# A two-layer transformer kernel: another order of values product, norm transposes and projection at the end of layer 2's attention, and a narrower causal mask product

## The chip, the cores and the metric

The kernel runs on one NeuronCore of a Trainium2 chip. The metric is the device time of one execution in microseconds (us): the median over several runs. TensorE (PE in the profile) multiplies matrices, VectorE is DVE, ScalarE is ACT, GpSimd is POOL, SyncE is SP and issues nearly all transfers. A difference of 0.3% (2.2 us here) is about what a measurement of this kernel can tell from no change.

## What is computed

Input x has 4 sequences of 256 tokens with 256 features. Two layers, each with pre-norm attention and a pre-norm mixture of experts:

```python
x = L0_attn_x
x = x + _L0_attn_ref(_layernorm(x), ...)   # 16 heads of 16, 4 key/value groups, causal, biases, no output projection
x = x + _L0_ffn_ref(_layernorm(x), ...)    # 8 experts of 640, top 2 by sigmoid, and 2 shared experts
x = x + _L1_attn_ref(_layernorm(x), ...)   # the same heads; out @ Wo + bo
x = x + _L1_ffn_ref(_layernorm(x), ...)    # shared W1, W2, W3 of 896; per expert LoRA of rank 32, top 2 by softmax
```

The last part, cut:

```python
rw, sel = jax.lax.top_k(softmax(x @ Wg.T), 2);  rw = rw / rw.sum(-1)
for k in range(2):
    e = sel[:, k]
    x1 = x @ W1.T + lora(A1[e], B1[e]);  x3 = x @ W3.T + lora(A3[e], B3[e])
    x2 = silu(x1) * x3
    out = out + (x2 @ W2.T + lora(A2[e], B2[e], x2)) * rw[:, k:k + 1]
```

## The kernel before

The 1024 tokens are 8 tiles of 128 (`NT`), or 2 halves of 512 columns (`NC`, `cols(h)`). Nearly all products are of fp32r values split in a high and a low part (`high` on ScalarE, `low` on VectorE or GpSimd), so that one product is three matmuls (`three`, lines 1328 to 1330). Nothing is scheduled by a program: each engine has one hand-written list of instructions, and the engines are tied by semaphores alone. The order in an engine's list is the order of its work.

**Attention** (`attention`, run for layer 1 as l = 0 and layer 2 as l = 1) is a pipeline of 8 steps n, each for one sequence and two key/value groups. The heads stand in rows of 64: `rows_of` is rows 0 to 63 for slot 0 and rows 64 to 127 for slot 1, and every score matmul of slot 0 is followed by one of slot 1 in the other half of the rows, into another PSUM bank. A first set of scores (`scores_late`, 16 a layer, and `scores_early`, 8 a layer) gives VectorE the row maxima (line 903). Into these scores a causal mask is added by four more matmuls per set (lines 1444 and 1463): `rotated[:, c]` holds an identity, for c = 1 turned by 64 rows, and `causal[:, c]` the values 0 and -1e30. So for each c and slot, 64 queries get their mask over 128 keys. A second set of scores (lines 1492 to 1515) goes to ScalarE's exponentials (line 630), GpSimd zeroes the masked part of the result (lines 427 and 441, in `causal_zeros`), and `values` multiplies with the values (lines 1532, 1535). `values_to_tokens` turns the outcome (line 1544), and `finish` on VectorE divides by the sums (lines 931, 933).

**The end of layer 2's attention** already does work of the next part. After the tokens of the first two sequences are finished, TensorE turns them (`attended(0)`), multiplies by Wo (`project(0)`), VectorE adds the result to x and takes the norm's moments (`add_projected(0)`, `ln_moments(0)`). GpSimd makes 1/sqrt(var + eps) in two small instructions (`ln(3, (0,))`, lines 377, 380), VectorE applies the norm (`ln_norm(3, 0)`, line 859), TensorE turns the rows to features (`to_features(3, 0)`, line 1347, 8 transposes), ScalarE and VectorE split them (`xt_high`, `xt_low`, line 845). For the other half of the tokens the same comes after the last step: `attended(1)`, `project(1)`, `add_projected(1)`, `ln_moments(1)`, `ln(3, (1,))`, `ln_norm(3, 1)`, `to_features(3, 1)`.

**Before the expert loop** (`ffn1`) stand for each half c: the router product (`router`), its turning to tokens (`router_to_tokens`, line 1637), the choice of experts on VectorE (`centred_logits` from line 1198, `choose1`), the products with A1 and A3 (`lora_down`, into `AH`, `AL`), and masks by expert (`spread`), with which `AH` and `AL` are multiplied: on VectorE for the first weight (`lora_masked`, line 1247) and on GpSimd for the second (`masked_diff`, line 516), for each in two parts k. The loop itself has 14 turns (7 slices of the 896 columns for each half c); at its start TensorE needs the masked values of k = 0 in `first_lora` and of k = 1 in `second_slot` (line 1812), ScalarE's silu (line 797) and VectorE's products (lines 1272, 1278).

In the last step of layer 2's attention TensorE's list reads:

```python
if l == 1 and n == 7:
    to_features(3, 0)
values(2 * n)                      # end of the loop over n
values(B * G - 1)
values_to_tokens(B * G // 2 - 1)
```

Of the kernel before, what the change touches and what calls it, by code (L numbers as in the profile page):

```python
# [39 lines left out]
E = 8  # L40
# [38 lines left out]
def two_layers(nc, x, wqkv0, bqkv0, wqkv1, bqkv1, wo, bo, wr, w0, we, a13, w1, out):  # L79
# [13 lines left out]
    with ctx:  # L93
# [153 lines left out]
        def spread_bank(n):  # L247

            return PB[4 + n % 4 if n >= 8 else 6 + n % 2]
# [94 lines left out]
        def _(pool):  # L344
# [71 lines left out]
            def causal_zeros(l):  # L416
# [13 lines left out]
                for n in range(B * G // 2):  # L430
# [75 lines left out]
            def masked_diff(c):  # L506
# [12 lines left out]
            ln(3, (0,))  # L519
            ab_low(1)  # L520
            ln(3, (1,))
            for c in range(NC):
                masked_diff(c)
# [6 lines left out]
        def _(act):  # L530
# [12 lines left out]
            def router_logits(l, c):  # L543
# [4 lines left out]
                a.activation(LT1[:] if l else LT[:, cols(c)], PB[4 + c][0:E, :], ACT.Copy).then_inc(sem("logits_T"), 1)  # L548

            def at_high(h):  # L550
                for kt in range(KT):
                    act.wait_ge(sem("at_T"), h * KT + kt + 1)
                    high(XTh[:, kt, cols(h)], PB[4 + kt][:], "at_hi")
# [68 lines left out]
            def softmax(l):  # L622
# [44 lines left out]
                if l == 1:  # L667
                    xt_high(3, (0,))
# [80 lines left out]
            def lora_high(c, ws=range(2)):  # L749
                for w in ws:  # L750
                    for et in range(ET):
                        act.wait_ge(sem("lora_mm"), 4 * c + 2 * w + et + 1)
                        if c:

                            act.wait_ge(sem("ma_dve"), 8)
# [19 lines left out]

            router_logits(1, 0)
            at_high(1)
# [53 lines left out]
        def _(dve):  # L831
# [42 lines left out]
            def at_low(h):  # L874
                for kt in range(KT):
                    dve.wait_ge(sem("at_hi"), h * KT + kt + 1)
                    low(XTl[:, kt, cols(h)], PB[4 + kt][:], XTh[:, kt, cols(h)], "at_lo")

            def add_projected(h):

                for t in range(4 * h, 4 * h + 4):
                    dve.wait_ge(sem("wo_mm"), t // 2 + 1)
                    dve.wait_ge(sem("x_bo"), t + 1)
                    bank = PB[(4 if h else 6) + t // 2 % 2]
# [13 lines left out]
            def attend(l):  # L898
# [56 lines left out]
                for n in range(B * G // 2):  # L955
# [239 lines left out]
            def centred_logits(c):  # L1195
                ts = chunk_tiles(c)
                dve.wait_ge(sem("logits1"), c + 1)
                chain(v.tensor_copy(logits[:, ts, :], PB[4 if c else 6][:, 0:4 * E].rearrange("p (t e) -> p t e", t=4)))
# [36 lines left out]
            def lora_masked(c):  # L1235

                dve.wait_ge(sem("a_lo"), 4 * c + 4)
                if c:
                    dve.wait_ge(sem("x3_mm"), 2 * FT1 * c)
                for w, k in ((0, 0), (0, 1)):  # L1240
                    if c and k:
                        down_output(0)
                    dve.wait_ge(sem("spread_in"), 8 * c + (MASK_D if k else MASK_0))
                    for et in range(ET):
                        m = MSK[:, et, 2 * k, 4 * c:4 * c + 4, :]
                        for dst, src in ((MAh, AH), (MAl, AL)):
# [784 lines left out]
```

## Time and profile before

| what | value |
|---|---|
| median of 3 runs | 749.58 us (748.64 to 751.05) |
| the profiled execution, its own time | 750.78 us |
| its span, first to last instruction | 749.0 us |
| PE, share of the span | 661.1 us (88%) |
| DVE | 387.1 us (52%) |
| ACT | 276.2 us (37%) |
| POOL | 228.5 us (31%) |
| chain that ended last, by engine | PE 76%, DVE 15%, ACT 3%, DMA 2% |

The span splits into layer 1's attention (to about 107 us), its experts (to about 390 us), layer 2's attention (to about 502 us), the part before the expert loop (to about 541 us) and the loop. "Busy" of PE is modelled, since matmuls overlap. The chain of waits is followed back from the last instruction, at each step to what released it. `PEclk` and the granted clock are shares of 2.4 GHz.

### The profile page before, as it was taken

Reading aid. Unit: us, or ns where it says so; the run is one execution under the profiler, and the core shown is the slowest. Engines: PE = TensorE matmul, PEld = TensorE weight load, DVE = VectorE, ACT = ScalarE, POOL = GpSimd, SP = SyncE. Lnnn points to the kernel's source line nnn. Section 1 sums busy time; section 2 is a strip of 40 time slices with the busy share of each in tenths; the row PEclk is TensorE's granted clock in tenths of the full one; section 3 lists DMA queues with packets and bytes.
Section 4 is the critical chain, followed back from the end, with each engine's and each line's share of the span. In section 5 each row is a group of like instructions: output and inputs, shape, how many; then the busy total and the mean of one; then the engine's idle time right before and its main releaser. Section 6 shows DMA issues by size and latency. Waiting matters only on the chain.

```text
span 749.0 us, 10751 instructions
## 1 busy us (share of the span) xinstructions
PE 661.1 (88%) x3873; PEld 478.7 (64%) x3873; DVE 387.1 (52%) x844; ACT 276.2 (37%) x489; POOL 228.5 (31%) x257
## 2 busy tenths in 40 slices
PE   1999978999989999999946999966799999799994
PEld 1756645778756666666635666645578887588873
DVE  7555853753343333333326656738844446944444
ACT  3456544343311212111123566633553333133331
POOL 7023360167002121212253033633512321823210
PEclk9999999999999999999986999989899999999997
DMA  2600028573222221212144000100101211021100
GB/s 78 214 1 2 2 102 361 203 255 107 112 79 39 33 43 30 43 29 44 15 81 144 1 2 2 27 39 0 43 1 52 76 58 69 1 82 45 71 0 29
DMA packets 20595, 48.95 MB, mean 65 GB/s; under 512 B 2368, under 2 KB 13504, under 8 KB 20544
## 3 DMA queue, kind: packets, MB, share of 16 engines
q1 hardware_dynamic: 16464, 43.11, 16.7%
q0 software_dynamic: 4080, 5.15, 4.2%
q8 instruction: 33, 0.54, 0.3%
q14 instruction: 18, 0.15, 0.1%
HBM read 37.82 MB, written 10.43 MB: 64 GB/s over the span
## 4 chain that ended last, share of the span: by engine, by line
PE 76%; DVE 15%; ACT 3%; DMA 2%; issue 2%; POOL 1%; SPq 0%; DVEq 0%; ACTq 0%; POOLq 0%
PE PB L1717 11%; PE PB L1328 11%; PE PB L1330 10%; PE PB L1329 10%; PE PB L1767 7%; PE PB L1812 5%; PE PB L1725 3%; DVE XNP L859 2%; PE PB L1410 2%; PE PB L1532 2%; DVE MX L903 2%; PE PB L1760 2%; PE PB L1492 2%; PE PB L1411 1%; DVE MAl L1247 1%
## 5 line engine op out<-in xcount | busy, mean ns | idle before, releaser
L384 POOL TENSOR_TENSOR W1L<-W1R,W1H 128x1024 fp32r<-128x1024 f32 (+1 forms) x28 | 52.4, 1875 | 120.1 <-ACT W1H L535 120.1
L1717 PE MATMUL PB<-WE,XGT 128*128 x184 | 84.6, 603 | 0.4 <-issue 0.4
L491 POOL DMA_INDIRECT total<-RY,out_row x23 | 36.0, 1566 | 155.8 <-DVE RY L1187 155.8
L903 DVE TENSOR_REDUCE MX<-PB 128x2 f32<-128x512 f32 (+1 forms) x96 | 60.8, 684 | 37.6 <-PE PB L1463 24.6
L735 ACT ACTIVATE RHT<-PB 128x512 f32<-128x512 f32 x23 | 13.7, 597 | 142.0 <-PE PB L1760 142.0
L630 ACT ACTIVATE P<-PB 128x512 f32<-128x512 f32 x96 | 52.1, 595 | 24.2 <-PE PB L1495 20.0
L1767 PE MATMUL PB<-WE,RHT 128*128 x230 | 55.7, 389 | 0.8 <-ACT RHT L735 0.8
L1272 DVE TENSOR_TENSOR XM<-SK,PB 128x512 f32<-128x512 f32 x28 | 19.2, 686 | 71.8 <-PE PB L1330 38.0
L1717 PEld LDWEIGHTS PB<-WE,XGT 128*128 128x128 f32 x184 | 33.9, 193 | 34.9 <-issue 34.7
L535 ACT ACTIVATE XKh<-XK 128x512 fp32r<-128x512 f32 x42 | 26.6, 633 | 76.2 <-DVE XK L1278 74.9
L1347 PE MATMUL PB<-ident,XNP 128*128 128x128 f32 x80 | 16.0, 366 | 42.3 <-DVE XNP L859 42.3
L427 POOL TENSOR_SCALAR_AFFINE_SELECT P<-P 128x256 f32<-128x256 f32 x64 | 26.8, 421 | 77.5 <-ACT P L630 75.4
L1767 PEld LDWEIGHTS PB<-WE,RHT 128*128 128x128 f32 x230 | 41.8, 190 | 12.5 <-issue 7.7
L1347 PEld LDWEIGHTS PB<-ident,XNP 128*128 128x128 f32 x80 | 13.0, 191 | 44.1 <-DVE XNP L859 27.9
L1179 DVE COPY RHT<-PB 128x128 f32<-128x128 f32 x23 | 6.7, 292 | 65.1 <-PE PB L1760 65.1
L845 DVE TENSOR_TENSOR XKl<-XK,XKh 128x512 fp32r<-128x512 f32 x42 | 29.1, 693 | 12.8 <-ACT XKh L535 12.3
L1328 PE MATMUL PB<-XKh,W1H 128*128 128x512 f32 x84 | 33.1, 395 | 2.8 <-DVE XKl L845 1.6
L384 POOL TENSOR_TENSOR WL<-WR,WH 128x768 fp32r<-128x768 f32 x10 | 18.7, 1870 | 47.4 <-ACT WH L535 47.4
L1328 PE MATMUL PB<-XTh,WH 128*128 128x512 f32 x80 | 32.4, 406 | 0.5 <-ACT counts L700 0.5
L1330 PE MATMUL PB<-XKl,W1H 128*128 128x512 f32 x84 | 32.8, 391 | 0.0
L1329 PE MATMUL PB<-XKh,W1L 128*128 128x512 f32 x84 | 32.7, 389 | 0.0
L1329 PE MATMUL PB<-XTh,WL 128*128 128x512 f32 x80 | 31.9, 399 | 0.0
(273 smaller groups left out, 1623.3 us busy)
## 6 DMA issues: line engine op xcount, KB each, us to landing
WE<-in_we SPq DMA_DIRECT2D x16, 960.0 KB, 7.6
W1R<-in_w SPq DMA_DIRECT2D x14, 768.0 KB, 4.3
WR<-in_w SPq DMA_DIRECT2D x10, 384.0 KB, 3.5
slots<-empty SPq DMA_DIRECT2D x1, 2990.0 KB, 11.6
XG<-slots SPq DMA_DIRECT2D x23, 130.0 KB, 2.1
X<-in_x SPq DMA_DIRECT2D x4, 256.0 KB, 4.2
total<-X SPq DMA_DIRECT2D x1, 1024.0 KB, 4.7
X<-total SPq DMA_DIRECT2D x4, 256.0 KB, 3.4
```

The lines of the kernel that those rows point to most:

```text
L384: g.tensor_tensor(dst, src, f32(hi), ALU.subtract).then_inc(sem(then), 1)
L491: g.indirect_dma_start(out=total0, out_offset=bass.IndirectOffsetOnAxis(ap=out_row[:, i % 4:i % 4 + 1], axis=0), in_=RY[:, i % 2, :], in_o ...
L630: a.activation(dst(slot), src, ACT.Exp, scale=D ** -0.5).then_inc(sem("exp"), 1)
L845: v.tensor_tensor(dst, src, f32(hi), ALU.subtract).then_inc(sem(then), 1)
L903: v.tensor_reduce(out_(slot), bank_view(PB[A_BANKS[(2 * unit + slot) % 4]][:]), axis=AX.X, op=ALU.max)\
L1328: mm(out_, wh, xh, start=start, stop=False)
L1329: mm(out_, wl, xh, start=False, stop=False)
L1330: return mm(out_, wh, xl, start=False, stop=stop)
L1347: last = nc.tensor.transpose(bank(kt)[:, tsl(t)], XN[:, 4 * h + t, tsl(kt)], ident[:])
L1717: last = mm(PB[3 * (j % 2) + n][:], XGT[:, j % 2, kt, :], cols_of(ev, kt * WGU + n * 512, 512), start=kt == 0, stop=kt == KT - 1)
L1767: last = mm(PB[7][:, 128:128 + H], RHT[:, i % 2, k, :], cols_of(before, KT * WGU + k * H, H), start=k == 0, stop=k == IT0 - 1)
L1812: last = mm(PB[w][:], a_, b_[:, w, 1, et, :], start=False, stop=(et == ET - 1 and b_ is MAl), skip_group_check=True)
```

## The change

Four things are done. In layer 2's last step GpSimd makes the norm's factors ahead of the last zeroings, TensorE does the last two values products ahead of the transposes of the normed half, and VectorE and ScalarE take those transposes after `finish` and `values_out`. In `ffn1` the transposes of the attended second half and `project(1)` stand ahead of the router and of the second `lora_down`. On VectorE the low part of the normed second half stands between the two parts of the expert masks; the second weight's masks stay on GpSimd as they were. And the causal mask product covers 64 keys instead of 128 where the first 64 keys get zeros only. The PSUM banks of several of these steps change with it.

```diff
@@ xt_bank, spread_bank
-            return PB[4 + kt if n == 3 else 6 + kt if n == 1 and h == 1 else KT * h + kt]
+            return PB[4 + 2 * h + kt if n == 3 else 6 + kt if n == 1 and h == 1 else KT * h + kt]
-            return PB[4 + n % 4 if n >= 8 else 6 + n % 2]
+            return PB[4 + n % 4 if n >= 8 else 4 + n % 2]
@@ gpsimd
                     if l == 1 and n in (6, 7):
                         w1_low(0, (n - 6,))
+                    if l == 1 and n == 7:
+                        ln(3, (0,))
                     on_all_queries(2 * n)
...
-            ln(3, (0,))
             ab_low(1)
             ln(3, (1,))
@@ scalar
-                if l == 1:
-                    xt_high(3, (0,))
                 values_out(B * G // 2 - 1)
...
+            xt_high(3, (0,))
+            at_high(1)
             router_logits(1, 0)
-            at_high(1)
             lora_high(0, (0,))
@@ vector
                     if l == 1 and n == 7:
                         ln_norm(3, 0)
-                        xt_low(3, (0,))
...
+            xt_low(3, (0,))
             at_low(1)
             centred_logits(0)
...
             ln_norm(3, 1)
-            lora_masked(0)
+            lora_masked(0, 0, 0)
             xt_low(3, (1,))
+            lora_masked(0, 1, 0)
@@ tensor
+                def masked(bank, slot, i, j, k0):
+                    r, first = rows_of[slot], 64 if i != slot else 0
+                    keys = bank[:].rearrange("p (j k) -> p j k", j=j)[:, :, k0 + first:k0 + 128]
+                    return mm(keys, rotated[r, i, :], causal[r, i, first:].unsqueeze(1).broadcast_to([64, j, 128 - first]),
+                              start=False, stop=(i == 1))
...
-                            last = mm(banks[slot][:].rearrange("p (j k) -> p j k", j=4), rotated[r, c, :],
-                                      causal[r, c, :].unsqueeze(1).broadcast_to([64, 4, 128]), start=False, stop=(c == 1))
+                            last = masked(banks[slot], slot, c, 4, 0)
...
-                    if l == 1 and n == 7:
-                        to_features(3, 0)
                     values(2 * n)
                 values(B * G - 1)
+                if l == 1:
+                    to_features(3, 0)
                 values_to_tokens(B * G // 2 - 1)
...
+                pe.wait_ge(sem("x_att1"), 4)
+                attended(1)
                 router(1, 0)
                 pe.wait_ge(sem("exp"), 96)
                 lora_down(0, 0)
                 pe.wait_ge(sem("logits_T"), NC + 1)
-                pe.wait_ge(sem("x_att1"), 4)
-                router_to_tokens(1, PB[6], range(4))
-                attended(1)
+                router_to_tokens(1, PB[5], range(4))
+                project(1)
                 lora_down(0, 1)
-                project(1)
```

GpSimd, last step of layer 2's attention (`W1L`, `ABl` are low parts of weights, `P_64` and `P_54` the exponentials that are zeroed, `rstd` the norm's factors):

```order
 L384 TENSOR_TENSOR W1L<-W1R,W1H 128x512
-L427 AFFINE_SELECT P_64<-P_64 128x2x128 x2
-L441 AFFINE_SELECT P_54<-P_54 128x512 x2
-L427 AFFINE_SELECT P_64<-P_64 128x2x128 x2
 L377 TENSOR_SCALAR vareps<-meanvar 128x4
 L380 TENSOR_TENSOR rstd<-vareps,mhalf 128x4
+L427 AFFINE_SELECT P_64<-P_64 128x2x128 x2
+L443 AFFINE_SELECT P_54<-P_54 128x512 x2
+L427 AFFINE_SELECT P_64<-P_64 128x2x128 x2
 L384 TENSOR_TENSOR ABl<-ABR,ABh 128x768
```

The two instructions of the norm's factors now stand ahead of the last six zeroings.

TensorE, the same step and the start of `ffn1`, before (`XNP` are the rows that are turned, `OTS` the values product, `wrh` the router's weight):

```order
L1492 MATMUL PB<-QS,KS 128x512 x2
L1495 MATMUL PB<-NM,HOT 128x256 x4
L1347 MATMUL PB<-ident,XNP 128x128 x8
L1532 MATMUL PB<-P_64,VAP 17x256 x4
L1535 MATMUL PB<-P_54,VAP 17x128 x4
L1544 MATMUL PB<-ident,OTS 128x128 x4
L1328 MATMUL PB<-XTh,wrh 8x512
```

(the rows of lines 1532 and 1535 stand there twice), and in the changed kernel:

```order
L1497 MATMUL PB<-QS,KS 128x512 x2
L1500 MATMUL PB<-NM,HOT 128x256 x4
L1537 MATMUL PB<-P_64,VAP 17x256 x4
L1540 MATMUL PB<-P_54,VAP 17x128 x4
L1347 MATMUL PB<-ident,XNP 128x128 x8
L1549 MATMUL PB<-ident,OTS 128x128 x4
L1347 MATMUL PB<-ident,XNP 128x128 x8
L1328 MATMUL PB<-XTh,wrh 8x512
```

Both values products have moved ahead of the transposes of the normed half, and the transposes of the attended second half have come in ahead of the router.

VectorE, from the second half's norm to the expert loop, before (`MAh`, `MAl` are the masked values, two instructions of each for a part k):

```order
L859 TENSOR_SCALAR XNP<-X,meanvar,rstd 128x256 [waits ln_rstd]
L1247 TENSOR_TENSOR MAh<-AH,MSK 128x512 [waits spread_in,a_lo]
L1247 TENSOR_TENSOR MAl<-AL,MSK 128x512
L1247 TENSOR_TENSOR MAh<-AH,MSK 128x512 [waits spread_in]
L845 TENSOR_TENSOR XTl<-PB,XTh 128x512 [waits xt_hi] x2
L1272 TENSOR_TENSOR XM<-SK,PB 128x512 [waits silu1,x3_mm]
```

and in the changed kernel:

```order
L859 TENSOR_SCALAR XNP<-X,meanvar,rstd 128x256 [waits ln_rstd]
L1244 TENSOR_TENSOR MAh<-AH,MSK 128x512 [waits spread_in,a_lo]
L1244 TENSOR_TENSOR MAl<-AL,MSK 128x512
L845 TENSOR_TENSOR XTl<-PB,XTh 128x512 [waits xt_hi] x2
L1244 TENSOR_TENSOR MAh<-AH,MSK 128x512 [waits spread_in]
L1270 TENSOR_TENSOR XM<-SK,PB 128x512 [waits silu1,x3_mm]
```

The split of the normed second half now comes after four mask products instead of eight.

## Rows read from the trace of the kernel before

**Rows 1.** The page: PE busy, its clock in 40 slices, the maxima of line 903

```profile
PE 661.1 (88%) x3873; PEld 478.7 (64%) x3873; DVE 387.1 (52%) x844; ACT 276.2 (37%) x489; POOL 228.5 (31%) x257
PEclk9999999999999999999986999989899999999997
L903 DVE TENSOR_REDUCE MX<-PB 128x2 f32<-128x512 f32 (+1 forms) x96 | 60.8, 684 | 37.6 <-PE PB L1463 24.6
```

**Rows 2.** Windows: stretch, length, busy PE, PEld, DVE, ACT, POOL; clock, DMA, GB/s

```profile
491.00:497.00 6.00, 0.24 (x3) 0.10 (x2) 2.86 (x4) 1.08 (x2) 3.99 (x6) 0.70 0.00 0
```

**Rows 3.** Whom PE waited for from 491 to 541: us, times, longest

```profile
PE PB L1347 <- DVE XNP L859: 11.6, 2, 5.8
PE PB L1328 <- DVE XTl L845: 3.9, 1, 3.9
```

**Rows 4.** Timeline of POOL: start, duration of the group, instruction, idle time before it

```profile
487.97 0.89 POOL L427 TENSOR_SCALAR_AFFINE_SELECT P<-P 128x256 f32<-128x256 f32 x2 [2.33 <-ACT P L630]
489.94 1.22 POOL L441 TENSOR_SCALAR_AFFINE_SELECT P<-P 128x512 f32<-128x512 f32 x2 [1.08 <-ACT P L630]
491.74 0.89 POOL L427 TENSOR_SCALAR_AFFINE_SELECT P<-P 128x256 f32<-128x256 f32 x2 [0.58 <-ACT P L630]
492.60 0.23 POOL L377 TENSOR_SCALAR vareps<-meanvar 128x4 f32<-128x4 f32 x1
492.91 1.04 POOL L380 TENSOR_TENSOR rstd<-vareps,mhalf 128x4 f32<-128x4 f32 x1
```

**Rows 5.** Timeline of DVE, end of layer 2's attention

```profile
488.09 0.38 DVE L854 BATCH_NORM_AGGREGATE meanvar<-stats 128x2 f32<-128x6 f32 x4
490.25 0.42 DVE L933 TENSOR_TENSOR XNP<-PB,rden 128x256 f32<-128x256 f32 x1
493.99 2.86 DVE L859 TENSOR_SCALAR XNP<-X,meanvar,rstd 128x256 f32<-128x256 f32 x4 [3.31 <-POOL rstd L380]
502.42 0.26 DVE L931 RECIPROCAL rden<-PB 128x16 f32<-128x16 f32 x1 [2.19 <-PE PB L1544]
509.32 0.18 DVE L1198 COPY logits<-PB 128x32 f32<-128x32 f32 x1
```

**Rows 6.** Timeline of PE, from the last steps of layer 2's attention to the loop

```profile
487.20 0.62 PE L1532 MATMUL PB<-P,VAP 128*17 128x256 f32 x8
...
496.90 1.97 PE L1347 MATMUL PB<-ident,XNP 128*128 128x128 f32 x8 [5.76 <-DVE XNP L859]
...
502.14 0.47 PE L1328 MATMUL PB<-XTh,wrh 128*8 128x512 f32 x1
...
506.45 0.41 PE L1637 MATMUL PB<-ident,LT 8*128 8x8 f32 x4
506.79 1.09 PE L1347 MATMUL PB<-ident,XNP 128*128 128x128 f32 x8
...
545.13 0.39 PE L1328 MATMUL PB<-XTh,W1H 128*128 128x512 f32 x1
```

**Rows 7.** Timeline of DVE, second norm and expert masks

```profile
519.14 4.71 DVE L859 TENSOR_SCALAR XNP<-X,meanvar,rstd 128x256 f32<-128x256 f32 x4 [0.30 <-POOL rstd L380]
...
530.62 2.89 DVE L1247 TENSOR_TENSOR MAl<-AL,MSK 128x512 fp32r<-128x512 f32 x1
...
535.71 1.28 DVE L845 TENSOR_TENSOR XTl<-PB,XTh 128x512 fp32r<-128x512 f32 x2
```

**Rows 8.** Timeline of ACT at the loop's start

```profile
540.78 0.61 ACT L535 ACTIVATE XKh<-XK 128x512 fp32r<-128x512 f32 x1
...
544.25 0.60 ACT L797 ACTIVATE SK<-PB 128x512 f32<-128x512 f32 x1
```

**Rows 9.** The chain that ended last, layer 1's attention: start, duration, what

```profile
48.38 0.45 PE PB L1463 x4
...
50.38 0.23 PE PB L1495 x4
...
50.85 0.23 PE PB L1444 x4
```

More of the change, by code:

```diff
@@ L504, in _, with masked_up @@
             causal_zeros(1)
-            def masked_diff(c):
+            ab_low(1)
+            ln(3, (1,))
+            def masked_up(c):
                 pool.wait_ge(sem("a_lo"), 4 * c + 4)
@@ L552, in at_high @@
                     act.wait_ge(sem("at_T"), h * KT + kt + 1)
-                    high(XTh[:, kt, cols(h)], PB[4 + kt][:], "at_hi")
+                    high(XTh[:, kt, cols(h)], PB[4 + 2 * h + kt][:], "at_hi")
             def ab_high(half):
@@ L753, in lora_high @@
                         if c:
-                            act.wait_ge(sem("ma_dve"), 8)
+                            act.wait_ge(sem("ma"), 8)
                             act.wait_ge(sem("ma_pool"), 8)
@@ L876, in at_low @@
                     dve.wait_ge(sem("at_hi"), h * KT + kt + 1)
-                    low(XTl[:, kt, cols(h)], PB[4 + kt][:], XTh[:, kt, cols(h)], "at_lo")
+                    low(XTl[:, kt, cols(h)], PB[4 + 2 * h + kt][:], XTh[:, kt, cols(h)], "at_lo")
             def add_projected(h):
@@ L1197, in centred_logits @@
                 dve.wait_ge(sem("logits1"), c + 1)
-                chain(v.tensor_copy(logits[:, ts, :], PB[4 if c else 6][:, 0:4 * E].rearrange("p (t e) -> p t e", t=4)))
+                chain(v.tensor_copy(logits[:, ts, :], PB[7 if c else 5][:, 0:4 * E].rearrange("p (t e) -> p t e", t=4)))
                 settle()
@@ L1233, in down_output, with lora_masked @@
                 v.tensor_copy(DT1[:, 1, cols(c)], PB[7][:]).then_inc(sem("dt_dve1"), 1)
[L1235 to L1246, printed above, removed]
-                            v.tensor_tensor(dst[:, w, k, et, :], f32(src[:, w, et, :]), m, ALU.mult)\
-                             .then_inc(sem("ma_dve"), 1)
+            def lora_masked(c, k, w):
+                if k == 0 and w == 0:
+                    dve.wait_ge(sem("a_lo"), 4 * c + 4)
+                    if c:
+                        dve.wait_ge(sem("x3_mm"), 2 * FT1 * c)
+                dve.wait_ge(sem("spread_in"), 8 * c + (MASK_D if k else MASK_0))
+                for et in range(ET):
+                    m = MSK[:, et, 2 * k, 4 * c:4 * c + 4, :]
+                    for dst, src in ((MAh, AH), (MAl, AL)):
+                        v.tensor_tensor(dst[:, w, k, et, :], f32(src[:, w, et, :]), m, ALU.mult).then_inc(sem("ma"), 1)
+            xt_low(3, (0,))
             at_low(1)
@@ L1315, in _ @@
                     lora_low(1, (1,))
-                    lora_masked(1)
+                    lora_masked(1, 0, 0)
+                    down_output(0)
+                    lora_masked(1, 1, 0)
                 else:
@@ L1443, in scores_late @@
                         for slot, r in enumerate(rows_of):
-                            last = mm(banks[slot][:].rearrange("p (j k) -> p j k", j=2)[:, :, 128:256], rotated[r, c, :],
-                                      causal[r, c, :].unsqueeze(1).broadcast_to([64, 2, 128]), start=False, stop=(c == 1))
+                            last = masked(banks[slot], slot, c, 2, 128)
                             if c:
@@ L1607, in attended @@
                 pe.wait_ge(sem("att"), 8 * 1 + 4 * h + 4)
-                transpose_half(h, lambda kt: PB[4 + kt], "at_T")
+                transpose_half(h, lambda kt: PB[4 + 2 * h + kt], "at_T")
             def project(h):
@@ L1617, in project @@
                 for t in range(4 * h, 4 * h + 4):
-                    o = PB[(4 if h else 6) + t // 2 % 2][:, (t % 2) * H:(t % 2) * H + H]
+                    o = PB[6 + t // 2 % 2][:, (t % 2) * H:(t % 2) * H + H]
                     for kt in range(KT):
@@ L1918, in ffn1 @@
                 pe.wait_ge(sem("logits_T"), NC + 2)
-                router_to_tokens(1, PB[4], range(4, 8))
+                router_to_tokens(1, PB[7], range(4, 8))
                 for c in range(NC):
```

14 lines of the change are left out of this document (6 added, 8 removed).

## Prediction

> **What bounds the kernel now.** The page comes first: TensorE is busy for 88% of the span and its clock is near full nearly everywhere, but besides slices 21 and 22 (the end of layer 1's experts) and the last one, slices 27 and 29 (487 to 506 and 524 to 543 us) show 8 tenths [rows 1]. So there is little to win except where TensorE stands still, or in its own work. The windows around these slices show where it stands: from 491 to 497 us it is busy for 0.24 of 6.0 us, at a mean granted clock of 0.70 [rows 2]. Then the list of whom PE waited for, from 491 to 541 us: 11.6 us in two waits of up to 5.8 us for the norm on VectorE (line 859), and 3.9 us for XTl, the low part of the normed second half [rows 3]. These 15.5 us all stand on the chain of waits, as TensorE has no other work in its list there. The timelines of GpSimd and VectorE give the reason for the first wait: GpSimd's factors (492.91 + 1.04) come only after the zeroings of the last step, the last of which waits for ScalarE's last exponentials, while the moments were ready at 488.47 [rows 4, 5]. VectorE's norm starts at 493.99, and TensorE may turn nothing before 496.9 [rows 6]. The second wait (518 to 524 us) is the same for the other half; there nothing stands ahead that can be left out. The third is that of XTl, which VectorE makes at 535.71, after eight mask products [rows 7].
>
> **The change, step by step.** Times are those of the profiled execution.
>
> 1. *Factors ahead of the zeroings.* 492.60 to 493.95 is 1.35 us for the two instructions; after the moments (488.47) with 0.1 us on the way the factors are there at 489.9. The first zeroings, which began at 487.97, wait until then. That is a new wait of GpSimd: queued behind it are the six zeroings, and for these only the last two values products of TensorE.
>
> 2. *Norm against zeroings.* VectorE is free for the norm at 490.67 [rows 5]. Four instructions of it take 1.4 us alone, but beside GpSimd they take 2.86 us in one place and 4.71 us in another [rows 5, 7], where the two engines go by turns: one norm instruction after each of GpSimd's. Whether that holds against zeroings no row of this pairing shows. Bounds: 1.4 us for the norm with no delay for GpSimd, and 4.7 us. I take turns: 1.4 us of norm and 1.65 us of zeroing (two of 0.61, one of 0.41 us) end the norm at 493.8, and the last zeroing at 494.2. Freely running engines would end at 492.1 and 492.8. The Trainium skill, "SBUF — State Buffer", says that VectorE and GpSimd take a shared port pair by an exclusive lock for a whole instruction when VectorE runs in a 2-port mode; by it the turns are right, and without it the sum below would be 1.3 us larger.
>
> 3. *Values products first.* TensorE is through with its scores at 491.1 and now stands still for the zeroings only: to 492.7 for the first product, to 494.2 for the second, which ends at 495.0 (about 0.8 us for one, 0.62 of it for line 1532 [rows 6]). These are short stops, so I expect the full clock. The 8 transposes take 1.0 instead of 1.97 us (1.09 where the clock is full, all [rows 6]), ScalarE's copy of the values product hides beside them, its 4 transposes end at 496.7. `finish` starts at 496.75 instead of 502.42 [rows 5]: 5.7 us earlier.
>
> 4. *Up to the logits.* `finish` ends at 497.45, the low part of the norm takes 1.3 us (now behind `finish`, on the path), router and first A product take 4.3 us (502.14 to 506.45 [rows 6]), turning 0.4 us: the centred logits start at 503.55 instead of 509.32, 5.8 us earlier. `attended(1)` and its ScalarE and VectorE copies fit beside that, as they need some 1.1 us on each engine. `project(1)` follows the turning on TensorE, while VectorE adds its result only behind the logits, their low parts and `choose1`, some 5 us on: free. The second `lora_down` now stands behind it, but its low part is wanted on VectorE only after the moments: free as well.
>
> 5. *To the first masks.* From here to the fourth mask product (which ends at 530.0, one instruction ahead of the row at 530.62 [rows 7]) the list of VectorE is unchanged and nearly without gaps, so it keeps the 5.8 us: 524.2. GpSimd's masks keep their place beside it.
>
> 6. *XTl between the masks.* It is done at 525.5. The router of the second half no longer waits: first lora products to 527.1, router to 528.5, turning to 529.5, ScalarE's two mask copies to 530.1. All this, 4.6 us on the path before, now lies beside the last four mask products. These meet GpSimd's low parts of the weights, which held one of them for 2.89 us [rows 7]. Bounds: 2.7 us for four alone, 5.7 us as before. I take 4.6 us (one waits for the rest of GpSimd's large instruction, one for its small one): 530.2. Then lines 1272 and 1278 (1.5 us) and ScalarE's XKh at 531.7 instead of 540.78 [rows 8]: 9.1 us earlier.
>
> 7. *What is late next.* ScalarE still loads two function tables after XKh and ends the silu 4.07 us after XKh's start (540.78 to 544.85 [rows 8]): 535.8. TensorE's second turn, which began at 545.13 without waiting [rows 6], begins at 535.85, after a stop of about 1 us that was not there. Gain: **9.3 us**. The loop behind it is tied to no fixed time: TensorE is busy without a gap, weights are loaded a turn ahead. Nothing gives the gain back.
>
> 8. *Narrow mask.* 96 of 192 mask matmuls lose half their columns: 64 lose 128 columns, 32 lose 256. At 2.4 GHz that is 53 and 107 ns, 6.8 us in all, but the two row halves run together: four of 256 columns take 0.23 us, four of 512 take 0.45 us on the chain [rows 9], that is two rounds and not four. In each round one of the pair keeps its full width (slot 0 in the first, slot 1 in the second), so both rounds stay as long if matmuls start in the list's order. Bounds: 0, and half of 6.8 us, 3.4 us, if the fourth may start beside the third. I take nothing on TensorE and 0.5 us on VectorE: slot 0's scores are ready 0.05 to 0.1 us earlier, and the chain runs over the maxima behind them (24.6 us of waits for line 1463 [rows 1]) in some six places. The Trainium skill ("TensorE: Matmul & The Clock Gate", on what each phase is for) says that matmuls stay in program order, which speaks against this part of the change: by it the 3.4 us shrink to what VectorE makes of it.
>
> Sum: 9.3 + 0.5 = 9.8 us. Against the execution's own 750.78 us that gives 741.0; the median is 1.2 us lower than that execution, so the forecast is 749.58 − 9.8 = **739.8 us**.
>
> **Rivals.**
>
> *The row halves really overlap unevenly.* Of the 3.4 us all but the stretches bounded by VectorE count, about 3. For it: the halves run together now. Against: the list's order. 749.58 − 9.3 − 3.0 = 737.3. The Trainium skill, "TensorEngine Tiling (Array Packing)", key properties, calls tiles independent, which is for it.
>
> *More collisions of VectorE and GpSimd.* The norm takes the full 4.71 us and each zeroing waits as long again (1.2 us more), the last masks take 5.7 us (1.1 us), and one clock drop behind TensorE's stops brings back half of the 1 us of the transposes. 749.58 − 7.0 = 742.6. For it: two places where this is seen. Against: less work of GpSimd lies in that stretch now.
>
> *Slower: uneven pairs drain the array.* After a matmul over other rows TensorE shows 0.43 instead of 0.23 us. If a pair of unequal length needs that 0.2 us too, twice per group, then 48 groups lose 19 us: 749.58 − 9.8 + 19.2 = 759.0. It decides from 0.2 us per group on, where the gain of 9.8 us is gone. Against: line 1495's matmuls of 256 columns follow those of 512 in the same rows and take 0.23 us for four, without such a step [rows 9]; but these pairs are even within themselves.
>
> *The wait comes back elsewhere.* The normed half is turned later in the list; if the norm ends as late as 495.5 or the zeroings do, TensorE stands still for 4 us and its clock falls, the first step yields 3 us instead of 5.7, and the sum is 6: 743.6. I count it with the second rival.
>
> **How the numbers follow.** Forecast 0.66 (738 to 741.5), uneven overlap 0.12, collisions 0.16 (742 to 744), drains 0.04, and 0.02 that all this nets to nothing. The range reaches from 735.5, an uneven overlap with masks that meet nothing, to 742.8, where the collisions' own value lies; about 0.15 is left out. A measurement of this kernel can tell about 0.3% from no change. Faster by more than that (below 747.3) is 0.94, within 0.3% 0.02, slower 0.04.
>
> **What would show it.** In the changed profile: TensorE's waits for line 859 fall from two to one (about 5 us left); the factors of the first half at 489.9; `finish` near 496.8 and the logits near 503.6 (less what layer 1 gained); the transposes of the first half at about 1 us; XTl near 524.2 and no wait of TensorE for it; the silu near 535.2; a wait of about 1 us for that silu. The mask groups on the chain keep 0.23 and 0.45 us. It is wrong if the zeroings end after 495.5, if `finish` is less than 4 us earlier, if the last four masks take over 6 us, or if the two attention stretches up to 491 us change by more than 1.5 us.

## The result and the profile after

The changed kernel takes 737.44 us (median of 4 runs, 736.94 to 739.2) against 749.58 (4 runs, 748.64 to 751.05): a ratio of 0.9841, with a 95% interval from 0.9817 to 0.9864. The forecast was 739.8 us, with a range from 735.5 to 742.8. The profiled execution is the longest of the four, 739.2 us; its span is 737.4 us, against 749.0 before.

From the page of the changed kernel: busy time of the engines, TensorE's clock in 40 slices, the maxima of line 903.

```profile
PE 659.7 (89%) x3873; PEld 479.9 (65%) x3873; DVE 384.9 (52%) x844; ACT 276.7 (38%) x489; POOL 229.0 (31%) x257
PEclk9999999999999999999995989999899999899997
L903 DVE TENSOR_REDUCE MX<-PB 128x2 f32<-128x512 f32 (+1 forms) x96 | 60.6, 683 | 38.8 <-PE PB L1423 38.6
```

Against [rows 1], TensorE is busy for about as long in a span that is 11.6 us shorter. What went is standing still. The maxima still wait for the mask product. The window over the stretch of [rows 2]:

```profile
491.00:497.00 6.00, 4.97 (x46) 3.34 (x42) 3.16 (x6) 2.85 (x6) 1.67 (x1) 1.00 0.02 3
```

TensorE is busy for 4.97 of 6.0 us where it was for 0.24, and at the full clock. Whom it waited for from 480 to 535 us (in all, times, longest):

```profile
PE PB L1347 <- DVE XNP L859: 3.3, 1, 3.3
PE PB L1328 <- DVE MAl L1244: 2.1, 1, 2.1
PE PB L1328 <- ACT SK L797: 1.0, 1, 1.0
PE PB L1347 <- DVE XNP L933: 0.9, 1, 0.9
PE PB L1537 <- POOL P L443: 0.9, 1, 0.9
```

The 11.6 us for the norm [rows 3] are now 3.3 us in one wait, and the 3.9 us for XTl are gone. Three short waits are new: for the zeroings, for `finish` (line 933) and for the silu (line 797). GpSimd's timeline shows the first cause removed:

```profile
487.00 1.04 POOL L380 TENSOR_TENSOR rstd<-vareps,mhalf 128x4 f32<-128x4 f32 x1
488.02 0.78 POOL L427 TENSOR_SCALAR_AFFINE_SELECT P<-P 128x256 f32<-128x256 f32 x2
...
489.98 0.86 POOL L427 TENSOR_SCALAR_AFFINE_SELECT P<-P 128x256 f32<-128x256 f32 x2
```

The factors end at 488.04. That is as early as the forecast had them: everything up to the last step runs 1.86 us earlier here (the last pair of score products starts at 488.06 instead of 489.92), and 488.04 + 1.86 is 489.9. The six zeroings then take 2.82 us instead of 3.00 [rows 4], although VectorE's norm runs beside the last four of them. VectorE, to the logits:

```profile
486.22 0.38 DVE L854 BATCH_NORM_AGGREGATE meanvar<-stats 128x2 f32<-128x6 f32 x4
...
488.73 2.26 DVE L859 TENSOR_SCALAR XNP<-X,meanvar,rstd 128x256 f32<-128x256 f32 x4
493.24 0.26 DVE L931 RECIPROCAL rden<-PB 128x16 f32<-128x16 f32 x1 [2.25 <-PE PB L1549]
...
499.98 0.19 DVE L1197 COPY logits<-PB 128x32 f32<-128x32 f32 x1 [3.30 <-PE PB L1642]
```

The norm takes 2.26 us, longer than the 1.4 us of four alone and shorter than the turns of the forecast. The single instructions of both engines show how (the first two of the four pairs):

```profile
488.73 0.80 DVE L859 TENSOR_SCALAR XNP<-X,meanvar,rstd 128x256 f32<-128x256 f32 x1
488.75 0.64 POOL L443 TENSOR_SCALAR_AFFINE_SELECT P<-P 128x512 f32<-128x512 f32 x1
489.33 0.69 POOL L443 TENSOR_SCALAR_AFFINE_SELECT P<-P 128x512 f32<-128x512 f32 x1
489.45 0.72 DVE L859 TENSOR_SCALAR XNP<-X,meanvar,rstd 128x256 f32<-128x256 f32 x1
```

Each instruction of the norm ends 0.15 us after a zeroing ends (489.53 and 489.38, 490.17 and 490.02; the other two likewise). So VectorE does one of them per zeroing. GpSimd hardly notices: the two pairs of zeroings beside the norm take 1.27 and 0.86 us, where they took 1.22 and 0.89. TensorE in the same stretch:

```profile
488.06 0.98 PE L1497 MATMUL PB<-QS,KS 64*128 64x512 f32 x2
...
490.17 0.62 PE L1537 MATMUL PB<-P,VAP 128*17 128x256 f32 x8 [0.89 <-POOL P L443]
...
491.67 1.09 PE L1347 MATMUL PB<-ident,XNP 128*128 128x128 f32 x8
492.60 0.60 PE L1549 MATMUL PB<-ident,OTS 128*128 128x128 f32 x4
494.10 1.06 PE L1347 MATMUL PB<-ident,XNP 128*128 128x128 f32 x8 [0.90 <-DVE XNP L933]
```

Both values products, then the transposes of the normed half at 1.09 us instead of 1.97 [rows 6], then the attended half. VectorE from the second norm to the loop (answers to [rows 7]), and ScalarE at the loop's start ([rows 8]):

```profile
509.80 3.89 DVE L859 TENSOR_SCALAR XNP<-X,meanvar,rstd 128x256 f32<-128x256 f32 x4 [0.31 <-POOL rstd L380]
513.61 1.64 DVE L1244 TENSOR_TENSOR MAh<-AH,MSK 128x512 fp32r<-128x512 f32 x1
...
519.86 1.27 DVE L845 TENSOR_TENSOR XTl<-PB,XTh 128x512 fp32r<-128x512 f32 x2
521.06 2.77 DVE L1244 TENSOR_TENSOR MAh<-AH,MSK 128x512 fp32r<-128x512 f32 x1
523.75 1.78 DVE L1244 TENSOR_TENSOR MAl<-AL,MSK 128x512 fp32r<-128x512 f32 x1
525.46 0.68 DVE L1244 TENSOR_TENSOR MAh<-AH,MSK 128x512 fp32r<-128x512 f32 x1
...
526.66 0.67 DVE L1270 TENSOR_TENSOR XM<-SK,PB 128x512 f32<-128x512 f32 x1
```

```profile
528.16 0.63 ACT L536 ACTIVATE XKh<-XK 128x512 fp32r<-128x512 f32 x1 [0.56 <-DVE XK L1276]
...
530.36 1.28 ACT L797 ACT_TABLE_LOAD   x1
531.65 0.60 ACT L797 ACTIVATE SK<-PB 128x512 f32<-128x512 f32 x1
```

XTl stands between the masks at 519.86, where it was last at 535.71. The last four masks take 5.6 us, the first of them 2.77 us, since GpSimd's W1L starts at 520.92. TensorE's second turn starts at 532.39, where it was 545.13. Stretches of the two spans, cut at those marks:

| stretch | before, us | after, us | difference |
|---|---|---|---|
| start to the first product (input) | 24.69 | 23.88 | −0.8 |
| layer 1's attention, up to the first transposes of its next norm | 81.35 | 80.22 | −1.1 |
| layer 1's experts, layer 2's attention, up to its last score products | 383.88 | 383.96 | +0.1 |
| last score products to the loop's second turn | 55.21 | 44.33 | −10.9 |
| second turn to the end | 203.87 | 205.01 | +1.1 |

The 0.8 us of the first stretch are not the change's: in the profiles of the changed kernel and its variants TensorE's first transposes start anywhere from 9.1 to 10.5 us. The third and the last stretch hold drops of TensorE's clock that come and go between executions: in the window 420 to 445 us the granted clock was 1.00 before, 0.86 here and 0.93 when the same kernel ran again, and the last stretch took 203.4 to 205.4 us in the profiles of this kernel and its variants. They also make the whole times scatter by 2 us and more, so the experiments below are read by their stretches first and by their medians second. Each variant's stretch is from a single profile, and a drop of the clock can lie in it too.

### The profile page after: what moved, and what is told of

Its sections match the earlier page's. It is cut to its first block, busy times and chain, and to the rows that moved or that the text cites. A ratio compares the mean times of both kernels' runs of the same rounds, so it can differ in the third digit from the quotient of the medians.

```text
span 737.4 us, 10751 instructions
## 1 busy us (share of the span) xinstructions
PE 659.7 (89%) x3873; PEld 479.9 (65%) x3873; DVE 384.9 (52%) x844; ACT 276.7 (38%) x489; POOL 229.0 (31%) x257
## 4 chain that ended last, share of the span: by engine, by line
PE 74%; DVE 16%; ACT 5%; POOL 2%; issue 2%; DMA 2%; SPq 0%; DVEq 0%; ACTq 0%
PE PB L1722 11%; PE PB L1328 10%; PE PB L1330 10%; PE PB L1329 10%; PE PB L1772 7%; PE PB L1817 5%; PE PB L1730 3%; DVE XNP L859 2%; PE PB L1410 2%; DVE MX L903 2%; PE PB L1537 2%; PE PB L1765 2%; PE PB L1497 1%; PE PB L1411 1%; ACT P L631 1%
## 5 line engine op out<-in xcount | busy, mean ns | idle before, releaser
L427 POOL TENSOR_SCALAR_AFFINE_SELECT P<-P 128x256 f32<-128x256 f32 x64 | 26.9, 424 | 75.8 <-ACT P L631 73.8
L845 DVE TENSOR_TENSOR XKl<-XK,XKh 128x512 fp32r<-128x512 f32 x42 | 29.1, 692 | 12.9 <-ACT XKh L536 12.3
L1330 PE MATMUL PB<-XTl,WH 128*128 128x512 f32 x80 | 31.4, 392 | 0.0
## 6 DMA issues: line engine op xcount, KB each, us to landing
slots<-empty SPq DMA_DIRECT2D x1, 2990.0 KB, 11.6
```

What stands on the lines that cost most here:

```text
L845: v.tensor_tensor(dst, src, f32(hi), ALU.subtract).then_inc(sem(then), 1)
L1330: return mm(out_, wh, xl, start=False, stop=stop)
```

## The experiments

The first four kernels were measured beside the kernel before (748.94 us, 17 runs).

**The changed kernel again** (no edit).

> The changed kernel itself on the same chip, as the reference of the other three: 11.5 to 12.7 us faster than before. Its profile shows whether the drop of TensorE's clock in layer 2's attention (0.86 from 420 to 445 us) comes again (then it is a cost of the narrow mask) or not.

Measured: 734.58 us (734.16 to 737.77), ratio 0.9804, interval 0.9778 to 0.983. Layer 1's attention takes 80.21 us, and from the end of the moments to the second turn it is 45.82 us, where the first profile has 80.22 and 45.79. These two stretches repeat to 0.03 us; the 3 us between the two medians are not the code's.

**Wide mask product in the changed kernel.**

```diff
-                    r, first = rows_of[slot], 64 if i != slot else 0
+                    r, first = rows_of[slot], 0
```

> The changed kernel with the causal mask product over 128 keys again. Theory A (uneven pairs overlap; a group of four mask matmuls shrinks from 0.23 to 0.18 us and from 0.45 to 0.34 us on the chain, and about half of the 3.4 us of all groups reaches the end): 1.5 to 2.5 us slower than the changed kernel, so about 10.3 us faster than before. Theory B (both rounds stay as long, all of the gain is from the end of layer 2's attention): the changed kernel's time within 0.5 us, about 12 us faster than before.

Measured: 739.0 us (736.9 to 740.45), ratio 0.986, interval 0.9834 to 0.9886; above the changed kernel measured beside it (0.9804), and the intervals do not overlap. Layer 1's attention takes 82.56 us, of which a part is a lower clock at its end (0.94 from 78 to 105 us); the kernel before has 81.35 at the full clock, so 1.1 to 2.3 of the 4.4 us between the medians lie there. From the end of the moments to the second turn it is 47.2 us, 1.4 longer: the granted clock was 0.50 from 488.6 to 492.0 us, where the changed kernel had 1.00, and the last values products went slowly. The edit changes no instruction there, and one profile does not tell whether this drop belongs to it. The chain of waits of this kernel, layer 1's attention (start, duration, what):

```profile
44.31 0.23 PE PB L1423 x4
...
47.75 0.45 PE PB L1423 x4
```

and of the changed kernel in the same place:

```profile
43.78 0.18 PE PB L1423 x2
...
47.18 0.34 PE PB L1423 x2
...
49.34 1.09 ACT P L631 x2
```

A mask group that took 0.23 us takes 0.18 and one that took 0.45 takes 0.34: TensorE got shorter, and it was not to. Behind it the chain now runs over ScalarE's exponentials (1.09 us), which is why only a part of it arrives.

**Narrow mask product alone**, in the kernel before (the new `masked`, nothing else).

> The kernel before with nothing but the narrow mask. Theory A: 1.5 to 2.5 us faster than before, TensorE's mask groups on the chain at 0.18 and 0.34 us, and some new waits of TensorE for ScalarE's exponentials. Theory B: within 0.5 us of before, groups at 0.23 and 0.45 us. The waits between 491 and 541 us (11.6 and 3.9 us) stay as they were in both.

Measured: 747.38 us (744.88 to 750.39, 12 runs), ratio 0.9976, interval 0.9958 to 0.9994. The groups take 0.18 and 0.33 us, layer 1's attention 80.20 us, and TensorE's waits for the norm stay at 11.6 us in two and for XTl at 3.9 us. So this part alone is worth 0.5 to 3 us by the runs, and 1.1 us of layer 1's attention by the trace. Behind it this trace warns of the clock once more: from the end of the moments to the second turn it is 59.1 us, where the kernel before has 56.7 with the same instructions, as the granted clock was 0.50 all the way from 489.8 to 503.5 us (0.75 before).

Layer 2's part is seen when profiles with the same clock are compared. From the first mask group of layer 2 to its last score products it is 76.7 us with the wide product (the kernel before and the wide one above), and 75.8 us with the narrow one in six profiles below that have no drop there either. So layer 2's attention gives 0.9 us. With the drop between 420 and 445 us the narrow one takes 77.3 us (granted clock 0.93 in that window) or 78.8 us (0.86).

**Equal lengths side by side.** In the changed kernel slot 1 takes its two masks in the other order, so that both row halves have their long product first and their short one second.

```diff
-                def masked(bank, slot, i, j, k0):
+                def masked(bank, slot, turn, j, k0):
+                    i = turn if slot == 0 else 1 - turn
```

> The changed kernel with the mask matmuls paired by length: both wide ones first, then both narrow ones. If matmuls of the two row halves started strictly in the list's order and waited for each other, the unequal pairs would last two full rounds (0.45 us) and this order one and a half (0.34 us): 1.5 to 3 us faster than the changed kernel. If a free row half starts at once (theory A), groups stay at 0.34 and 0.18 us and the time within 0.5 us of the changed kernel; slot 0 is ready no earlier.

Measured: 735.47 us (732.88 to 740.39), ratio 0.9803, interval 0.9776 to 0.9831. The chain of waits:

```profile
44.85 0.18 PE PB L1425 x4
...
48.25 0.34 PE PB L1425 x4
```

0.18 and 0.34 us again, and 80.22 us of layer 1's attention. If the halves kept step, the order of the changed kernel would cost two long rounds (0.45 us) and this one a long and a short (0.34 us). Both cost the latter, so each row half goes on with its next product by itself. Nor is there a drain between unequal lengths.

The starts of the four matmuls in the changed kernel say it directly. Groups of line 1423 by shape, those in flight from 47.20 us on and those from 47.26 us on (count; shortest, median and longest, ns; first and last start; shapes):

```profile
L1423 PE MATMUL PB<-causal,rotated x3: 280/376/387, 47.0 to 47.1; 64*128 64x512 bf16 x2, 64*128 64x256 bf16 x1
```

```profile
L1423 PE MATMUL PB<-causal,rotated x4: 269/328/387, 47.0 to 47.2; 64*128 64x512 bf16 x2, 64*128 64x256 bf16 x2
```

The list is: slot 0 long, slot 1 short, slot 0 short, slot 1 long. At 47.20 us both long ones and one short one have started. So the fourth of the list (the long one of slot 1) runs, and the third (the short one of slot 0) is still to come behind its own half's long one.

The next four kernels undo one part of the order at a time (before: 749.31 us, 6 runs). The measure of each is the stretch from the end of the first half's moments (`meanvar`) to the second turn, 45.8 us in the changed kernel.

**Factors after the zeroings again.**

```diff
-                    if l == 1 and n == 7:
-                        ln(3, (0,))
...
+            ln(3, (0,))
             ab_low(1)
```

> The changed kernel, but GpSimd makes the first half's norm factors after the last zeroings again (as before). If the place in GpSimd's list carries step 1: the norm starts 3.3 us later (near 492.1), TensorE waits 3 us more for line 859, finish and all behind it come 3.0 to 3.5 us later, the time is 3 us above the changed kernel. Rival: the values product alone carries the gain, and this costs under 1 us.

Measured: 739.33 us (738.63 to 739.77), ratio 0.9874, interval 0.9855 to 0.9894; the stretch is 51.4 us, 5.6 longer. Whom TensorE waited for:

```profile
PE PB L1346 <- DVE XNP L858: 7.8, 2, 4.4
```

`finish` starts 11.3 us after the moments instead of 6.6. This is more than the 3 to 3.5 us expected. The norm ends 4.0 us later; the transposes behind it then run at half the clock (0.50 from 488.4 to 491.8 us), another 0.7 us up to `finish`; and the second half's norm takes 4.84 instead of 3.89 us, as GpSimd's masks here start 0.07 us after it and not 0.18. It is still the largest of the four parts.

**Transposes ahead of the values products again.**

```diff
+                    if l == 1 and n == 7:
+                        to_features(3, 0)
                     values(2 * n)
                 values(B * G - 1)
-                if l == 1:
-                    to_features(3, 0)
```

> The changed kernel, but TensorE turns the normed half ahead of the last two values products again. The norm ends at 491.0 now, so TensorE would wait for it instead of the zeroings, and the 1 us of transposes comes on the path of finish: finish 1.5 to 2.0 us later, and the time 1.5 to 2 us above the changed kernel. Rival: with the factors early, the order of TensorE no longer matters (under 0.5 us).

Measured: 736.22 us (735.89 to 738.03), ratio 0.9838, interval 0.9813 to 0.9862; the stretch is 47.8 us, 2.0 longer, `finish` 8.4 us after the moments. A part of the gain, and small once the factors are early.

**XTl behind all eight masks again.**

```diff
             lora_masked(0, 0, 0)
-            xt_low(3, (1,))
             lora_masked(0, 1, 0)
+            xt_low(3, (1,))
```

> The changed kernel with VectorE's eight mask products in one piece and XTl behind them, as before. My step 6: the router of the second half comes back on the path, 3.5 to 4.5 us slower than the changed kernel, and TensorE waits about 4 us for XTl again. Rival: the masks' collision with GpSimd (2.77 and 1.78 us for two products) is what counts, XTl's place costs only its own 1.3 us.

Measured: 736.95 us (735.01 to 742.31), ratio 0.9861, interval 0.9807 to 0.9915; the stretch is 49.4 us, 3.6 longer. TensorE's waits:

```profile
PE PB L1328 <- DVE XTl L845: 4.8, 1, 4.8
```

The wait for XTl is back, 4.8 us of it.

**Router and its turning ahead of the attended transposes again** (ScalarE's `at_high(1)` behind its `router_logits(1, 0)`, TensorE's `attended(1)` behind `router_to_tokens`, `project(1)` behind the second `lora_down`; VectorE's list as in the changed kernel).

> The changed kernel with the router and its turning ahead of the attended half's transposes, and project(1) last, as before. The logits on VectorE wait for the low parts of the attended half again: 2.0 to 2.8 us later than 499.98, and the time as much above the changed kernel. Rival: my step 4 counted nothing for this order, since I held the attended half to fit beside the router in both; then the cost is under 0.5 us.

Measured: 740.23 us (737.07 to 742.89), ratio 0.9896, interval 0.9865 to 0.9928; the stretch is 48.7 us, 2.9 longer. VectorE's timeline shows why:

```profile
497.02 1.29 DVE L845 TENSOR_TENSOR XTl<-PB,XTh 128x512 fp32r<-128x512 f32 x2 [6.06 <-ACT XTh L536]
498.23 0.18 DVE L1197 COPY logits<-PB 128x32 f32<-128x32 f32 x1
```

VectorE stands for 6.06 us at the low part of the attended half, which is ahead of the logits in its list. The logits come 9.2 us after `finish` instead of 6.7. The second half's norm is longer here too, 4.72 us.

The four undone parts add up to 14.1 us, more than the 10.9 us of the whole stretch. They overlap, and some carry a drop of the clock or a longer norm, so each is a size for itself and not a share.

The last four kernels try what the trace of the changed kernel shows as still in the way (before: 748.06 us, 11 runs).

**ScalarE's second router exponential, with its two table loads, behind the silu and SK of the turn.**

```diff
+                            router_exp(1)
...
-                        if it == 0 and k == 0:
-                            router_exp(1)
```

> ScalarE's exponential for the second half's router, with its two table loads, moves behind the last copy SK of the turn instead of between the silu and it. Theory (the stop of 1.0 us in front of the second turn is ScalarE's, which loads two tables between the silu and SK of k = 1): TensorE's wait for SK falls from 1.0 to under 0.3 us and the stretch from the moments (the first meanvar of the first half) to the second turn from 45.8 to 44.6 to 45.1 us; the whole 0.5 to 1.2 us shorter than the changed kernel. Rival (XKh and VectorE's products set the second turn anyway, the tables lie beside them): the stretch stays within 0.3 us of 45.8 and the wait for SK turns into one for XM or XKh.

Measured: 733.8 us (731.33 to 737.84), ratio 0.98, interval 0.977 to 0.983. The stretch is 44.60 us, 1.2 shorter, and the wait for SK is gone (0.4 us for a mask product in its place). The stop of step 7 was ScalarE's tables. By the way the second norm took 4.84 us here, as GpSimd's masks began 0.06 us after it instead of 0.18, and XTl came 1 us later; XKh did not, since the last masks then met less of W1L (4.7 us for four).

**GpSimd's next low part of weights waits for VectorE's masks.**

```diff
                     if it < NIT1:
+                        if it == 1:
+                            pool.wait_ge(sem("ma"), 8)
```

> GpSimd's low part of the second slice of weights waits until VectorE's eight masks are through. Theory (each meeting of a mask product with GpSimd's W1L costs VectorE a turn's wait; the path behind the masks is VectorE's up to XM, then ScalarE's): the last four masks take 2.7 us instead of 5.7, XM starts near 524 instead of 526.7, but ScalarE is busy with LT and the second router's tokens until about 527.6, so XKh comes only 0.3 to 1 us earlier: the whole 0 to 1 us shorter than the changed kernel. Rival (the weights' low part, now 3 us later, is wanted by TensorE's second turn): a new wait of TensorE for W1L of 1 us or more and nothing gained, or lost up to 1 us.

Measured: 734.59 us (731.08 to 737.35), ratio 0.9812, interval 0.9782 to 0.9842. VectorE from the last masks on:

```profile
516.21 0.68 DVE L1246 TENSOR_TENSOR MAh<-AH,MSK 128x512 fp32r<-128x512 f32 x1
...
518.62 0.67 DVE L1272 TENSOR_TENSOR XM<-SK,PB 128x512 f32<-128x512 f32 x1
519.39 2.29 DVE L1278 TENSOR_TENSOR XK<-XM,RW 128x512 f32<-128x512 f32 x1
```

The four masks take 2.4 us instead of 5.6, and XM is 3.2 us earlier in the stretch, as the theory had it. But the meeting has only moved: line 1278's product now takes 2.29 us beside W1L. XKh is 1.6 us earlier and the stretch 44.18 us, 1.6 shorter, more than the 0 to 1 us expected. ScalarE is free at 521.18 and XK arrives at 521.68, so ScalarE did not hold this up, as the theory had it. The rival's new wait for W1L did not come.

**GpSimd's masks wait for the second half's norm.**

```diff
+            pool.wait_ge(sem("xn"), 8 * 3 + NT)
             for c in range(NC):
                 masked_up(c)
```

> GpSimd's first mask products for the second weight wait until VectorE has made the norm of the second half. Theory (the four instructions of the norm take 3.9 us only because they take turns with GpSimd's mask products; the path to the second turn runs over this norm, its turning and XTl): the norm takes 1.3 to 1.5 us, TensorE's wait for line 859 falls from 3.3 us to about 1 us, and the stretch from the moments to the second turn from 45.8 to 43.3 to 44.3 us, 1.5 to 2.5 us off the whole. Rival (VectorE's own masks set the path: they must still meet GpSimd's masks, which now come 3 us later, and the second turn waits for ma_pool): the norm is as short, but the masks' end and XM keep their place within 0.5 us, TensorE gets a wait for GpSimd's MAl, nothing gained.

Measured: 732.88 us (730.99 to 737.33), ratio 0.9783, interval 0.9759 to 0.9808. VectorE's timeline, then GpSimd's, then TensorE's waits:

```profile
510.92 1.38 DVE L860 TENSOR_SCALAR XNP<-X,meanvar,rstd 128x256 f32<-128x256 f32 x4 [0.31 <-POOL rstd L380]
512.21 0.68 DVE L1245 TENSOR_TENSOR MAh<-AH,MSK 128x512 fp32r<-128x512 f32 x1
```

```profile
512.38 3.35 POOL L520 TENSOR_TENSOR MAh<-AH,MSK 128x512 fp32r<-128x512 f32 x1 [1.50 <-ACT MSK L769]
515.69 1.16 POOL L520 TENSOR_TENSOR MAl<-AL,MSK 128x512 fp32r<-128x512 f32 x1
```

```profile
PE PB L1329 <- POOL MAl L520: 3.4, 1, 3.4
PE PB L1348 <- DVE XNP L860: 0.7, 1, 0.7
```

The norm takes 1.38 instead of 3.89 us, and VectorE's first four masks 2.4 us. GpSimd's first mask is held for 3.35 us meanwhile, and TensorE then waits 3.4 us for the second weight's masks. XTl starts 26.9 us after the moments instead of 33.3, 6.4 us earlier, and the stretch is 43.8 us, only 2.0 shorter. Theory and rival both hold in part.

**All three together.**

> The three edits of the other kernels of this call together. Theory (they take away waits on one path, one after the other, so they add): the stretch from the moments to the second turn 41.5 to 43 us against 45.8, the whole 3 to 4 us shorter than the changed kernel, a ratio near 0.979 to the kernel before. Rival (one resource, GpSimd, ends up last: its masks and W1L are each pushed back by some 3 us): TensorE gets a wait for MAl or W1L of 1.5 us or more and the whole is no shorter than the best of the three alone.

Measured: 732.47 us (731.92 to 733.09), ratio 0.9785, interval 0.9761 to 0.981. The stretch is 43.81 us: nothing over the norm's edit alone. TensorE's waits:

```profile
PE PB L1329 <- POOL MAl L520: 3.4, 1, 3.4
PE PB L1329 <- DVE XKl L846: 0.5, 1, 0.5
```

The rival holds: GpSimd is the late one, its masks end at 519.06 (38.1 us after the moments, where they were 34.4), and what VectorE and ScalarE win waits for them. The last two kernels beat the one before by 2.2%. Against the changed kernel they are 2.0 us better by the stretch; by the runs they are below its first measurement (0.9817 to 0.9864) and overlap with its second (0.9778 to 0.983).

## Why the forecast held, and where it did not

The time lay in the range, 2.4 us below the forecast and 0.6 us below the 738 to 741.5 us to which the forecast gave its chance of 0.66. By the steps of the prediction (times of the changed kernel are put on the axis of before by adding 1.86 us):

| step | forecast | measured |
|---|---|---|
| 1 factors ready | 489.9 | 489.9 |
| 2 norm ends, last zeroing ends | 493.8, 494.2 | 492.85, 492.7 |
| 3 `finish` | 496.75 | 495.1 |
| 4 logits | 503.55 | 501.84 |
| 5 fourth mask ends | 524.2 | 521.8 |
| 6 last mask ends, XKh | 530.2, 531.7 | 528.6, 530.0 |
| 7 second turn | 535.85 | 534.25 |

1. *Factors.* Right, and by the undoing the largest part: 5.6 us of the stretch, of which 4.0 us are the norm's later end.
2. *Norm against zeroings: the term that was mis-sized at this end.* The turns came, but on VectorE's side alone. Each of its four instructions waited for a zeroing, and the norm took 2.26 us from 488.73 on. The forecast added the norm's own 1.4 us to the zeroings' time as well, as if GpSimd stood still meanwhile; it did not, the zeroings were as short as before. The Trainium skill, "SBUF — State Buffer", on who interferes with whom, has VectorE in a 2-port mode and GpSimd hold a shared port pair one at a time, each for a whole instruction. The trace agrees for VectorE, whose instructions end 0.15 us after each zeroing; whether GpSimd was held for 0.05 us or not at all these rows do not tell. In size the sum without turns (492.1 for the norm, 492.8 for the zeroings) was the better one: `finish` came 1.65 us earlier than forecast.
3. *Values first.* Right in kind: stops of 0.9 us at most, the full clock, 1.09 us for the transposes. It is worth 2.0 us.
4. *Up to the logits.* 6.74 us from `finish` to the logits, forecast 6.8. "Free" for the attended half is right only because it stands ahead of the router on all three engines; the other order costs 2.9 us.
5. *To the first masks.* Earlier by a further 0.7 us, as the norm took 3.89 us instead of 4.71 [rows 7]. With that TensorE's wait for it was 3.3 us, where about 5 us were forecast.
6. *XTl between the masks.* The mechanism is right (3.6 us when undone). The size of the last four masks was off: 5.6 us, at the far end of the bounds, for 4.6. That gave back 0.8 us of the lead in the table.
7. *What is late next.* Right: from XKh's start to the silu's end 4.09 us, forecast 4.07, then a stop of 0.96 us, which goes when the tables are moved. Gain of the stretch 10.9 us for 9.3. The loop behind it gave nothing back that the clock's scatter would not cover.
8. *Narrow mask: wrong mechanism.* "Nothing on TensorE" assumed that a row half cannot start its next product before the other half has finished. The groups fell to 0.34 and 0.18 us, three quarters, with unequal lengths side by side as with equal ones. The upper bound of 3.4 us was right for TensorE; 1.1 us of layer 1's half of it and 0.9 us of layer 2's reach the end of their attention, 2.0 us in all against the forecast 0.5. The Trainium skill, "TensorE: Matmul & The Clock Gate", on what each phase is for, says that matmuls stay in program order; for two row halves this trace disagrees, as the fourth product of a group started ahead of the third. The Trainium skill's page "TensorEngine Tiling (Array Packing)", key properties, says that tiles work independently, and the 0.34 us agree.

So 10.9 + 2.0 = 12.9 us were there, against 9.8 forecast; the first measurement shows 12.1 and the second 14.4. Of the rivals, the uneven overlap (737.3 us) was the true mechanism for the mask. It had a chance of only 0.12. That its value meets the median is in part luck, as it took 9.3 + 3.0 us where the stretches show 10.9 + 2.0. Of the collisions the one of the masks came (5.6 us) and the one at the norm cost less than forecast. The drain did not come. The fourth rival's sum does not follow from its terms: with 3 us instead of 5.7 in the first step, 9.8 becomes 7.1 and not 6, which is 742.5 us.

## What to carry to other kernels

When an engine waits for two tiny instructions behind long ones on another engine, move the tiny ones; it was the largest single part here. Before moving a collision of VectorE and GpSimd away, ask which of the two the next wait is for: each of the three last edits worked alone, and together they were worth only as much as one. And a mean over runs that scatter by 3 us cannot rank edits of 2 us. A stretch between two fixed instructions can, but look at the granted clock in it first. It repeated to 0.03 us although only the first of the two profiles has a drop from 520.0 to 523.5 us, but with a drop in another place the same instructions took 1.4 us more in one kernel and 2.4 us more in another.

## What the runs showed of the hardware that was not expected

- Matmuls in the two halves of the rows behave as two queues, and one of them can start ahead of an earlier one of the other half: 512 beside 256 columns and then 256 beside 512 take 0.34 us, as do 512 beside 512 and then 256 beside 256; two rounds of 512 take 0.45 us.
- VectorE's `tensor_scalar` beside GpSimd's `affine_select`: each of four ends 0.15 us after one of GpSimd's, and the four take 2.26 us against 1.38 alone. GpSimd's six take 2.82 us against 3.00. Beside GpSimd's `tensor_tensor` the same four take 3.89 us where GpSimd started 0.18 us after the first of them, and 4.84 us where it started 0.06 or 0.07 us after. In the kernel before, where it had started 0.06 us ahead, they took 4.71 us.
- Two-input products of VectorE and GpSimd usually take turns (1.64 and 1.60 us each). Where VectorE began first, four of its products ran at their own 0.60 us each and GpSimd's one was held for 3.35 us. Which of the two patterns comes was not settled.
